# A block filter on TensorE: blocks of 8 positions instead of 16, two frequencies a tile on the two halves of the array's rows

**Profile.** How to read it: one execution, slowest core, us unless ns; L and a number is a source line. 1 busy time by engine, 2 the same in 40 slices (tenths; PEclk the granted TensorE clock), 3 DMA queues, 4 the chain that set the end, 5 groups by cost and what they waited for, 6 DMA issues and landing times. The chain is left out here.

```text
span 741.8 us, 9432 instructions; the slowest of 8 cores (724.7 to 741.8 us)
## 1 busy us (share of the span) xinstructions
PE 537.6 (72%) x2943; PEld 401.9 (54%) x2943; DVE 499.0 (67%) x1326; ACT 368.0 (50%) x817; POOL 187.7 (25%) x311
## 2 busy tenths in 40 slices
PE   0774637992746968621726899998999992999785
PEld 0552312220526756411526798997999882777673
DVE  5979687995555878787508587885878826322168
ACT  0354115331755778507627586875877843221043
POOL 0385457964436123335100000000000000000006
PEclk9997587997787999955557999999999996999967
DMA  6696489247740000004764434334344251000000
GB/s 167 209 266 199 96 169 206 57 100 136 189 119 0 1 1 1 0 0 124 209 182 147 123 96 151 102 104 129 96 111 143 78 128 44 1 0 1 0 1 29
DMA packets 78548, 72.64 MB, mean 98 GB/s; under 512 B 12273, under 2 KB 73649, under 8 KB 76578
## 3 DMA queue, kind: packets, MB, share of 16 engines
q1 hardware_dynamic: 76690, 68.30, 34.3%
q10 hardware_dynamic: 1232, 1.64, 1.3%
q0 software_dynamic: 576, 2.10, 1.0%
HBM read 56.17 MB, written 14.40 MB: 95 GB/s over the span
## 5 line engine op out<-in xcount | busy, mean ns | idle before, releaser
L2426 DVE TENSOR_TENSOR s_w_low<-s_psw,s_w_high 128x288 fp32r<-128x288 f32 (+1 forms) x256 | 106.4, 447 | 22.5 <-ACT s_w_high L2390 22.4
L2390 ACT ACTIVATE s_w_high<-s_psw 128x288 fp32r<-128x288 f32 (+1 forms) x256 | 100.5, 407 | 31.5 <-PE s_psw L155 30.4
L153 PE MATMUL s_psw<-s_t_high,s_x_high 128*128 128x288 f32 (+1 forms) x256 | 76.8, 300 | 22.6 <-DVE s_t_low L2410 22.4
L154 PE MATMUL s_psw<-s_t_high,s_x_low 128*128 128x288 f32 (+1 forms) x256 | 75.9, 296 | 0.0
L155 PE MATMUL s_psw<-s_t_low,s_x_high 128*128 128x288 f32 (+1 forms) x256 | 75.8, 296 | 0.0
L2410 DVE TENSOR_TENSOR s_t_low<-s_t_low,s_t_high 128x306 fp32r<-128x306 f32 (+1 forms) x128 | 58.9, 461 | 22.0 <-ACT s_t_high L2374 21.8
L2374 ACT ACTIVATE s_t_high<-s_t_low 128x306 fp32r<-128x306 f32 (+1 forms) x128 | 57.7, 452 | 21.4 <-DMA s_t_low<-g_d 12.5
L2539 POOL MEMSET stu_me_low<- 128x24 f32 x4 | 0.3, 123 | 264.8 <-POOLq L2266 264.8
L153 PEld LDWEIGHTS s_psw<-s_t_high,s_x_high 128*128 128x128 f32 x256 | 49.4, 193 | 30.7 <-DVE s_t_low L2410 25.5
L154 PEld LDWEIGHTS s_psw<-s_t_high,s_x_low 128*128 128x128 f32 x256 | 49.4, 193 | 5.3
L155 PEld LDWEIGHTS s_psw<-s_t_low,s_x_high 128*128 128x128 f32 x256 | 49.4, 193 | 0.0
(11 more groups left out here) (467 smaller groups left out, 1506.5 us busy)
## 6 DMA issues: line engine op xcount, KB each, us to landing
s_t_low<-g_d SPq DMA_DIRECT2D x96, 153.0 KB
s_t_low<-g_d SPq DMA_DIRECT2D x32, 136.0 KB
xt_d<-xa SPq DMA_DIRECT2D x4, 1024.0 KB, 5.2
s_mload<-in_M_phi_plus SPq DMA_DIRECT2D x6, 512.0 KB, 8.8
s_mload<-in_M_phi_minus SPq DMA_DIRECT2D x6, 512.0 KB, 10.2
s_x_low<-xt_d SPq DMA_DIRECT2D x48, 64.0 KB
g_d<-big SPq DMA_DIRECT2D x2, 1120.0 KB, 7.7
acts<-in_x SPq DMA_DIRECT2D x4, 512.0 KB, 8.4
```

What stands on the lines that cost most here:

```text
L153: matmul(out, lhs[0], rhs[0], start=start, stop=False)
L154: matmul(out, lhs[1], rhs[0], start=False, stop=False)
L2390: act.activation(spread(w[0], n, q, s), bank(n, q, s), ACT.Copy).then_inc(w_high, 1)
L2426: v.tensor_tensor(spread(w[1], n, q, s), bank(n, q, s), spread(w[0], n, q, s).bitcast(F32), ALU.subtract)\
```

**Starting point.**

| | before |
|---|---|
| measured time, median of 3 (range) | 739.77 us (737.49 to 772.96) |
| profiled execution: span of the slowest core (core 1) | 741.8 us |
| spans of the 8 cores | 724.7 to 741.8 us |
| mean granted clock, core 1 | 0.855 |
| busy: TensorE / VectorE / ScalarE / GpSimd | 537.6 / 499.0 / 368.0 / 187.7 us |
| first filter matmul / end of the last low part of w | 394.1 / 600 us |
| table loads: 96 of 153 KB and 32 of 136 KB | on the SyncE queue |

**Reference program.**

```python
# u: (b, 4096, 128) tokens; phi: (4096, 16) filters; n = 8192
sgn = where(arange(sl) % 2 == 0, 1, -1)
Vf = rfft(phi, n=n, axis=0)
U_plus  = irfft(Vf[None, :, :, None] * rfft(u, n=n, axis=1)[:, :, None, :])[:, :sl]
U_minus = irfft(Vf[None, :, :, None] * rfft(u * sgn, n=n, axis=1)[:, :, None, :])[:, :sl] * sgn
out = einsum('btkd,k,kde->bte', U_plus, sigma ** 0.25, Mpp) \
    + einsum('btkd,k,kde->bte', U_minus, sigma ** 0.25, Mpm) \
    + sum over i < 3 of einsum('btd,de->bte', u shifted by i, M_u[i])
```

**Patch.** The blocks have 8 positions and there are 64 frequencies instead of 32. A tile holds two frequencies: one on rows 0 to 63 (8 half-segments x 8 positions), the other on rows 64 to 127. Each of the three passes becomes two matmuls with 64 rows each, alternating between the halves, each half into a bank of its own; one copy of ScalarE and one subtraction of VectorE then take both banks. `psw` is 3 slots of 2 banks. A step is 4 such tiles of one of 2 chunks (18 or 17 filters), and there are 8 groups x 2 chunks; the mixing matmuls have 256 columns. The tables are read as 9 x 2 x 18 (or 17) values for every row instead of 17 x 2 x 9 (or 8), in 64 loads instead of 128. The spectra of tokens and filters are stored with the frequency outermost, those of the tokens are loaded by one DMA a group into a ring of 4; the transforms around the stage have the same number and shapes of matmuls. Core of the diff:

```diff
-HB = 16
-NQ = 32
+HB = 8
+NQ = 64
...
-def some_spectra(a, g, n):
-
-    row = HB // 2 * ROW
-    return sub(a["xt_d"], (n * NQ + g * QG) * row, [[ROW, HB // 2], [row, QG], [1, ROW]])
+def some_spectra(a, g, first, count):
+
+    return sub(a["xt_d"], (128 * QP * g + first) * ROW, [[ROW, count], [128 * ROW, QP], [1, ROW]])
...
-NC = 4
-KC = [9, 9, 9, 8]
-K0 = [0, 9, 0, 9]
-PAR = [0, 0, 1, 1]
+NC = 2
+KC = [FT + 2, FT + 1]
 DL = 2 * HB
 COFF = [2 * DL * sum(KC[:c]) for c in range(NC)]
 GW = 2 * DL * sum(KC)
-QG = 8
-NGROUPS = NQ // QG
+QP = 4
+NGROUPS = NQ // (2 * QP)
+XRING = 4
...
+                sp.dma_start(xq[:, g % XRING, :, :, :].rearrange("p q s d -> p q (s d)"), some_spectra(a, g, 0, 128))\
+                  .then_inc(xq_loaded[g % XRING], 16)
...
-                             sub(a["g_d"], (n // NC * QG + q) * GW + COFF[c], [[NQ * GW, 8], [2 * KC[c], HB], [1, width]]))\
+                             sub(a["g_d"], (n // NC * QP + q) * 4 * SEGS * GW + COFF[c], [[GW, 4 * SEGS], [2 * KC[c], HB], [1, width]]))\
...
-            at = 64 * q + 32 * (s if PAR[c] == 0 else 1 - s)
-            return t[:, n % 2, 0:KC[c], at:at + 32]
+            c, to = n % NC, s if n % NC == 0 else 1 - s
+            columns = t[:, n % 2, 0:KC[c], 64 * q:64 * q + 64].rearrange("p k (h s j) -> p h k s j", h=2, s=2)
+            return columns[:, :, :, to, :]
 
         def bank(n, q, s):
-            i, kc = 2 * (n * QG + q) + s, KC[n % NC]
-            return psw[:, i % BANKS, 0:32 * kc].rearrange("p (j k) -> p k j", k=kc)
+            i, kc = 2 * (n * QP + q) + s, KC[n % NC]
+            return psw[:, i % SLOTS, :, 0:2 * HB * kc].rearrange("p h (j k) -> p h k j", k=kc)
...
+            for s in range(2):
+                src = acc[:, g % 2, 0:COLS].rearrange("e (f s r c) -> e f s r c", s=2, r=HB, c=2)[:, :, s, :, :]
+                dst = y[:, s, :, 4 * QP * g:4 * QP * g + 4 * QP].rearrange("e r (f c) -> e f r c", c=2)
+                act.activation(dst, src, ACT.Copy).then_inc(acc_copied, 1)
...
                     i, kc = 2 * m + s, KC[c]
-                    first = 2 * kc if PAR[c] and s else 0
-                    if i >= BANKS:
-                        pe.wait_ge(w_ready, i - BANKS + 1)
-                    passes(pe.matmul, psw[:, i % BANKS, 0:32 * kc], [x[:, g % 2, q, s, :] for x in xs],
-                           [t[:, m % RING, first:first + 32 * kc] for t in tf]).then_inc(filt_done, 1)
+                    first = 2 * kc if c and s else 0
+                    if i >= SLOTS:
+                        pe.wait_ge(w_ready, i - SLOTS + 1)
+                    for step, (xh, th) in enumerate(((0, 0), (1, 0), (0, 1))):
+                        for half in range(2):
+                            rows = slice(64 * half, 64 * half + 64)
+                            mm = pe.matmul(psw[:, i % SLOTS, half, 0:2 * HB * kc], xs[xh][rows, g % XRING, q, s, :],
+                                           tf[th][rows, m % RING, first:first + 2 * HB * kc], start=step == 0, stop=step == 2)
+                    mm.then_inc(filt_done, 1)
...
-                mats = stu.mo if PAR[c] else stu.me
-                mm = passes(pe.matmul, acc[:, g % 2, :], [x[:, K0[c] + kk, :] for x in mats],
+                        pe.wait_ge(acc_copied, 2 * (g - 1))
+                mats = (stu.me, stu.mo)[c]
+                mm = passes(pe.matmul, acc[:, g % 2, 0:COLS], [x[:, kk, :] for x in mats],
                             [x[:, n % 2, kk, :] for x in w], c == 0 and kk == 0, c == NC - 1 and kk == KC[c] - 1)
                 if kk == KC[c] - 1:
                     mm.then_inc(m_done, 1)
 
 
             for n in range(STEPS + 1):
-                for q in range(QG):
+                for q in range(QP):
                     if n < STEPS:
                         filt(n, q)
-                    if n and q < KC[(n - 1) % NC]:
-                        mix(n - 1, q)
-                if n and KC[(n - 1) % NC] > QG:
-                    mix(n - 1, QG)
+                    if n:
+                        kc = KC[(n - 1) % NC]
+                        for kk in range(kc * q // QP, kc * (q + 1) // QP):
+                            mix(n - 1, kk)
```

More of the change, by code:

```diff
@@ L114, in tables @@
     re_b[:, 0] = im_p[:, 0] = (-1.0) ** j
[L115 to L118, removed]
+    t["filter_dft"] = np.stack([np.concatenate([re, -im], 1), np.concatenate([im, re_b], 1)], 1)
+    t["segment_dft"] = np.concatenate([re[:NQ], im_p[:NQ]], 1)
     wt = np.where(q == 0, 1.0, 2.0)[:, None] / (2 * NQ)
[L120 to L123, removed]
+    t["block_idft"] = np.stack([wt * re[:NQ].T, wt * im_p[:NQ].T], 1).reshape(2 * NQ, NQ)
     i = np.arange(TAPS)
@@ L1452, in stage_mixer @@
     CONVS = 2 * NS
-    SPECTRUM = HB // 2 * ROW
+    SPECTRUM = HB * ROW
     SLOTS = CONVS + 17
@@ L1466, in stage_mixer @@
         un = [rows_of(xg), rows_of(yt), rows_of(bs), z[:, :, :, :, :].rearrange("p u i c m -> p (u i) (c m)")]
-        dft_raw = sb("s7_dft_raw", [2 * NQ, 128])
-        dft = [sb(f"s7_dft_{part}", [2 * NQ, 128], F32R) for part in ("high", "low")]
-        ub = [[sb(f"s7_ub{n}_{part}", [2 * NQ, SPECTRUM], F32R) for part in ("high", "low")] for n in range(2)]
+        dft_raw = sb("s7_dft_raw", [NQ, 128])
+        dft = [sb(f"s7_dft_{part}", [NQ, 128], F32R) for part in ("high", "low")]
+        ub = [[sb(f"s7_ub{n}_{part}", [NQ, SPECTRUM], F32R) for part in ("high", "low")] for n in range(2)]
         blocks = [m[64 * (n % 2):64 * (n % 2) + 64, :, :].rearrange("p i w -> p (i w)")[:, SPECTRUM * (n // 2):SPECTRUM * (n // 2) + SPECTRUM]
@@ L1516, in load_blocks @@
                 for h in range(2):
-                    sp.dma_start(blocks[j][NQ * h:NQ * h + NQ, :],
-                                 sub(a["u_d"], j * OWN * PIX + h * SPECTRUM, [[2 * SPECTRUM, NQ], [1, SPECTRUM]]))\
+                    at = NQ // 2 * h
+                    sp.dma_start(blocks[j][at:at + NQ // 2, :],
+                                 sub(a["u_d"], j * OWN * PIX + at * SPECTRUM, [[SPECTRUM, NQ // 2], [1, SPECTRUM]]))\
                       .then_inc(ub_loaded[j % 2], 16)
@@ L1522, in store_spectra @@
                 sp.wait_ge(x_copied, 4 * j + 4)
-                sp.dma_start(sub(a["xt_d"], j * 128 * SPECTRUM, [[SPECTRUM, 128], [1, SPECTRUM]]), xt[j % 2]).then_inc(x_stored[j % 2], 16)
+                sp.dma_start(sub(a["xt_d"], 2 * j * SPECTRUM, [[SPECTRUM, 2], [2 * PARTS * SPECTRUM, NQ], [1, SPECTRUM]]), xt[j % 2])\
+                  .then_inc(x_stored[j % 2], 16)
             def load_first(j):
                 sp.wait_ge(x_stored[j % 2], 16 * (j // 2 + 1))
-                for n in range(4 * j, 4 * j + 4):
-                    sp.dma_start(stu.x_first[8 * n:8 * n + 8, :, :, :].rearrange("p q s d -> p q (s d)"), some_spectra(a, 0, n))                      .then_inc(stu.x_first_loaded, 16)
+                for half in range(2):
+                    at = 64 * half + 2 * HB * j
+                    sp.dma_start(stu.x_first[at:at + 2 * HB, 0:QP, :, :].rearrange("p q s d -> p q (s d)"),
+                                 some_spectra(a, 0, at, 2 * HB)).then_inc(stu.x_first_loaded, 16)
             for j in range(PARTS - 1):
@@ L2141, in __init__ @@
         self.a, self.ps = k.a, ps
[L2142 to L2143 removed]
+        self.phi = room[:, 0:SEGS * GW // 2].rearrange("p (u f) -> p u f", u=SEGS)
+        self.g = room[:, SEGS * GW // 2:3 * SEGS * GW // 2].rearrange("p (u f) -> p u f", u=SEGS)
         self.fdft = k.sb("s8_fdft", [128, 2, 128], ctx=ctx)
@@ L2146, in __init__ @@
         self.stored = k.sem("s8_stored")
-    STEPS = [(pair, co, c) for pair in range(2) for co in range(2) for c in range(NC)]
+    STEPS = [(seg, co, c) for seg in range(SEGS) for co in range(2) for c in range(NC)]
     def load(self, sp):
@@ L2157, in transform @@
         for n in range(first, last):
-            pair, co, c = self.STEPS[n]
+            seg, co, c = self.STEPS[n]
             if n >= 2:
@@ L2161, in transform @@
             at, width = COFF[c] // 2, DL * KC[c]
-            pe.matmul(self.ps[:, n % 2, 0:width], self.fdft[:, co, :], self.phi[:, pair, at:at + width],
+            pe.matmul(self.ps[:, n % 2, 0:width], self.fdft[:, co, :], self.phi[:, seg, at:at + width],
                       start=True, stop=True).then_inc(self.done, 1)
@@ L2166, in keep @@
         for n in range(first, last):
-            pair, co, c = self.STEPS[n]
+            seg, co, c = self.STEPS[n]
             width = DL * KC[c]
             s.wait_ge(self.done, n + 1)
-            dst = self.g[:, pair, COFF[c]:COFF[c] + 2 * width].rearrange("p (d o k) -> p d o k", o=2, k=KC[c])[:, :, co, :]
+            dst = self.g[:, seg, COFF[c]:COFF[c] + 2 * width].rearrange("p (d o k) -> p d o k", o=2, k=KC[c])[:, :, co, :]
             s.activation(dst, self.ps[:, n % 2, 0:width].rearrange("p (d k) -> p d k", k=KC[c]), ACT.Copy).then_inc(self.copied, 1)
     def store(self, sp, pair):
-        sp.wait_ge(self.copied, 2 * NC * (pair + 1))
```

(164 more changed lines are left out.)

12 lines of the change are left out of this document (4 added, 8 removed).

**Outcome.** Run time went up by 7.3%.

The changed kernel takes 793.43 us (median of 4 runs, 790.77 to 795.19) against 739.03 us before: ratio 1.0733, with a 95% interval of 1.0705 to 1.0762. It is 54 us slower, where 702 us was forecast. The profiled execution has a span of 793.4 us on its slowest core, core 0. In some executions of these kernels the cores of one die ran at a lower clock and took longer; the ratios leave these out, and where they shift a median by more than 1 us the median without them is given.

What follows compares the result with a forecast made beforehand. TensorE was taken to bound the filter stage: 50 us of pairs and 99 of mixing make 149, with 9 for start and stalls and 8 for changes 166 us, 40 less; 702 us expected, 8 times in 10 between 686 and 729.

Steps and rivals of the forecast that it cites:

- Other stages keep their shapes.: Outside the filter stage: claimed that the other stages keep their shapes; the sum gave them no time.
- The strongest way to the other side: Filter stage: halves do not overlap and every mode change costs 0.15 us; stage 227 us, 761 us in all.
- the chance of 0.06 for slower: Whole kernel: slower by over 2% with 0.06, within 2% with 0.13, faster by over 2% with 0.81.
- Its price for a change between half-row and full-row work: Filter stage, case against the forecast: every change of mode costs 0.15 us, a term of 19 us.
- The filter stage: From 394 to 600 us on the slowest core, TensorE setting the pace: from 206 us to 166 us.
- Pairs of half-row matmuls side by side: Filter matmuls on TensorE: 768 half-row matmuls run as 384 pairs on different rows and banks, about 50 us.
- Mixing in 840 matmuls of 256 columns: Mixing on TensorE in the filter stage: 420 matmuls of 512 columns, about 97 us, become 840, about 99 us.
- The allowance of 8 us: Filter stage, TensorE: 128 changes between half-row and full-row work cost 8 us, not priced from a row.
- The 9 us for start and stalls: Filter stage: start and stalls stay the same 9 us as before the change.
- low parts of `w`: VectorE, filtered blocks: 256 operations of 447 ns, 106.4 us, become 128 of about 0.72 us, 92 us.
- low parts of the tables: VectorE, filter stage: low parts of the tables halve from 57.6 to about 29 us.
- Waits of TensorE for a bank: Filter stage: VectorE's 134 us lies close under TensorE's 149 us, so some waits for a bank come back.

**Why the prediction was wrong.**

**The main cause.** The change made the kernel slower because its stores of token spectra and filter tables to DRAM were written with an outermost dimension of 2 in the destination, and each was then carried by about 2 of the 16 DMA engines. A store of 1 MB of spectra took 19 us at 56 GB/s with a DMA share of 0.14, where it had landed in about 5 us with a share of 0.96; in the stretch where a compute engine waited for a transfer queued behind the tables' stores, the share was 0.13. With every one of these stores sent as two DMAs whose outermost dimension is 64, and nothing else altered, the changed kernel took 708.2 us instead of 793.4, and was faster than the kernel before by a ratio of 0.957 (0.9474 to 0.9666). With the spectra's stores alone mended it took 736.1 us; so they cost 57 us and the tables' stores, by the difference, 28 us. And the kernel before, given a destination of outermost dimension 2 by a gap of 512 bytes, went from 739.5 to 803.5 us; with outermost dimension 4, to 770.8 us. That the rows lie far apart in DRAM is not the reason: the mended stores wrote the same addresses fast, and the gapped ones wrote neighbouring addresses slowly.

The Trainium skill states this rule in "DMA: Bandwidth & Descriptors", section "Why a DMA increments its semaphore by 16 and not by 1": the number of engines is the largest one up to 16 that divides the slowest dimension, other than 1, of both access patterns. By it 128 rows against 2 gives 2 engines, and against 4 gives 4; the traces agree, with shares of 0.14 to 0.15 (2.2 to 2.4 engines) and 0.24 (3.8 engines) in the stretches shown.

**The step that failed.** "Other stages keep their shapes." With this sentence the prediction put everything outside the filter stage at no change. The matmuls there do keep their number and shapes, but the DMAs do not, and for them the sum had no term; the runs put that term at 85 us. Before, a store of spectra was `[128][row]`; after, `[2][64][row]`. The last of these stores is followed by nothing but the loads of the first spectra and the first filter matmul, so its 14 extra microseconds, and those of the stores queued ahead of it, stand wholly on the path: from the first token store of the mixer to the first filter matmul the slowest core took 114.3 us instead of 56.8.

**The strongest way to the other side.** It was said to be that the halves do not overlap, with 761 us. They do overlap; the kernel became slower for a reason that was not among those considered, and the chance of 0.06 for slower was too small for a diff that also rewrote the access patterns of the loads and stores around the stage. Its price for a change between half-row and full-row work, 0.15 us or 19 us in all, was nearer to what was measured than the 8 us of the forecast, as the next part shows.

**The filter stage.** It was forecast to go from 206 to 166 us and took 170.9 us (171.1 us with the stores mended): right in mechanism, 5 us short in size, and closer than its terms, since two of their errors partly cancel.
- Pairs of half-row matmuls side by side, 384 pairs for about 50 us: right. Pairs of 288 columns start 0.13 us apart. (The two starts that the prediction read for one full-row matmul are 0.14 us apart; its sum went by 0.13, which is what longer stretches of both kernels show.) The Trainium skill says in "TensorEngine Tiling (Array Packing)", under "Key Properties", that tiles on different parts of the array can run matmuls in parallel; the trace agrees.
- Mixing in 840 matmuls of 256 columns, about 99 us: right, 0.12 us from start to start.
- The allowance of 8 us for 128 changes between half-row and full-row work was mis-sized: they cost about 24 us. From the start of one tile to that of the next, 545.38 to 547.98 us, there are 2.60 us; six pairs (6 x 0.13) and twelve mixing matmuls (12 x 0.12) are 2.2 us. About 0.4 us a tile is lost, at its two changes: the first matmul or pair behind each starts about 0.1 us late and holds the next back by another 0.1 us. In the 60 tiles that alternate with mixing this makes an estimated 24 us. No run took the changes away, so that they alone cause it was not tried. The Trainium skill says in "TensorEngine Tiling (Array Packing)", under "Key Properties", that a change of tiling mode drains TensorE, which fits.
- The 9 us for start and stalls, carried over from before, was mis-sized too, and the other way. In both kernels about 6 us of mixing run behind the last low part, so what the stage really held above its matmuls was 206 - (197 - 6) = 15 us before and 171 - (149 - 6) = 28 us after. With 24 us for the changes some 4 us are left, instead of 15. That this term shrank was not forecast; it is luck, and it hid most of the error in the allowance.
- VectorE: low parts of `w` took 0.736 us each (0.72 forecast) and kept it busy for 89.0 us (92 forecast), low parts of the tables 30.2 us (29 forecast). It stayed below TensorE. Waits of TensorE for a bank, of which some were expected, came to 0.3 us.

With the stores mended the kernel takes 708.2 us, 6 us above the forecast of 702 and inside its range of 686 to 729. (The terms of the forecast, 40 us less than before, add up to 700; no term stands for the other 2 us.) Inside the filter stage the main gain came as forecast; the DMAs outside it, which had no term, decided the sign.

**What to carry to other kernels.**

When a change moves a layout, read every DMA that touches it, on the side of the store too, and look at the first number of each access pattern: a transposed row order must not put a dimension of 2 or 4 outermost. If the order is needed, send one DMA for each value of that dimension, so that the long dimension comes first; here that gave back 85 us for two small loops. In a profile the sign is a low DMA share (2 of 16 is 0.125) in a stretch where every compute engine waits.

**What the runs showed of the hardware that was not expected.**

- A DMA on few engines delays the wide ones queued behind it: a token store of 512 KB issued right behind a 2-engine store held the queue for 22.5 us instead of 4.9 us, and behind a 4-engine store for 16.2 us.
- The rate rises with the number of engines: 56 GB/s with two (28 GB/s each) and 79 GB/s with four (20 GB/s each) in the stretches shown, against 232 to 304 GB/s with sixteen. With four it was not steady: between 408 and 416 us of the same run it was 105 GB/s.
- Alternating six pairs of half-row matmuls with about 13 full-row ones left about 0.4 us a tile unused on TensorE at a granted clock of 1.00, about as much as three full-row matmuls of 256 columns.
